# A graph stage taken one batch at a time instead of two, written out without a loop

### Which function is being tuned?

```python
x = x + _L0_ffn_ref(...)                          # two experts' rows, gathered and weighted
x = x + _L1_gnn_ref(_layernorm(x), adj, L1_gnn_weight, L1_gnn_bias)
x = x + _L1_ffn_ref(_layernorm(x), ...)

def _L1_gnn_ref(x, adj, weight, bias):
    ...
    norm_adj = adj * deg_inv_sqrt[:, None] * deg_inv_sqrt[None, :]
    support = jnp.einsum('bni,io->bno', x, weight)
    output = jnp.einsum('nm,bmo->bno', norm_adj, support)
    return output + bias

def _layernorm(x, axis=-1, eps=1e-05):
    m = jnp.mean(x, axis=axis, keepdims=True)
    v = jnp.var(x, axis=axis, keepdims=True)
    return (x - m) / jnp.sqrt(v + eps)
```

### What was edited?

One batch is a block: 8 turns instead of 16, 8 blocks instead of 4, each product with 256 columns in place of 512 but finished in one turn, and the lags of all that follows the product shrink by 8. All turns are written out in a Python loop, with no loop on the chip. VectorE adds epsilon to the variance and the bias to the expert sum; GpSimd keeps the power and the gathers. The tile x3 has two buffers of one tile in place of two of a pair, and one store per tile.

```diff
--- before.py
+++ after.py
@@ -997,33 +997,32 @@
     NT = N // P
     KC = C // P
-    NP2 = T // N // 2
-    TP = 2 * NT
+    NB = T // N
...
-    LAG = dict(sum=3, norm=4, turn=5, support=6, keep=7, product=24, x3=26, norm4=27, turn4=28)
+    LAG = dict(sum=3, norm=4, turn=5, support=6, keep=7, product=16, x3=18, norm4=19, turn4=20)
...
-        x1s = m.sb("x1", [P, 2, TP, C])
+        x1s = m.sb("x1", [P, 2, NT, C])
...
-        x2b = m.sb("x2b", [P, 2, TP, C])
+        x2b = m.sb("x2b", [P, 2, NT, C])
...
-        sup = m.sb("sup", [P, 2, NT, 2, C])
-        x3 = m.sb("x3", [P, 2, 2, C])
+        sup = m.sb("sup", [P, 2, NT, C])
+        x3 = m.sb("x3", [P, 2, C])
...
-        def blocks(eng, body):
-
-            body(0, 0)
-            body(1, 1)
-            with eng.Fori(0, NP2 // 2 - 1) as k:
-                body(k * 2 + 2, 0)
-                body(k * 2 + 3, 1)
-            body(NP2, 0)
-            body(NP2 + 1, 1)
+        def blocks(body):
+
+            for p in range(NB + 3):
+                body(p, p % 2)
...
             def store(p, q, i):
-                n, r = i // 2, i % 2
-                if r == 0:
-                    sp.wait_ge(s_x3, p * TP + i + 2)
-                    sp.dma_start(x3_v[bass.ds(p, 1), n].rearrange("o p q c -> p (o q) c"), x3[:, n % 2]).then_inc(s_st[n % 2], 16)
-                sp.wait_ge(s_xT[1], p * TP + i + 3)
-                sp.dma_start(xT_v[bass.ds(p, 1), r * NT + n].rearrange("o p k n -> p (o k) n"),
+                sp.wait_ge(s_x3, p * NT + i + 1)
+                sp.dma_start(x3_v[bass.ds(p, 1), i].rearrange("o p c -> p (o c)"), x3[:, i % 2, :]).then_inc(s_st[i % 2], 16)
+                sp.wait_ge(s_xT[1], p * NT + i + 3)
+                sp.dma_start(xT_v[bass.ds(p, 1), i].rearrange("o p k n -> p (o k) n"),
                              xT4[:, i % 4, :].rearrange("p (k n) -> p k n", k=KC)).then_inc(s_s[i % 4], 16)
...
             def scale(k, p, i):
 
                 s = i % 2
-                pool.wait_ge(s_mv[k], p * TP + i + 1)
-                pool.sem_inc(s_pt, 1)
-                nc.gpsimd.tensor_scalar(ve[k][:, s:s + 1], mv[k][:, s, 1:2], EPS, None, ALU.add).then_inc(s_ve[k], 1)
-                pool.wait_ge(s_ve[k], p * TP + i + 1)
+                pool.wait_ge(s_ve[k], p * NT + i + 1)
                 nc.gpsimd.tensor_tensor(rstd[k][:, s:s + 1], ve[k][:, s:s + 1], neghalf[:, :], ALU.pow).then_inc(s_rstd[k], 1)
...
-            def after_sum(p, q, i):
-                scale(0, p, i)
...
-                nc.gpsimd.tensor_tensor(x2b[:, q, i, :], x2[:, i % 2, :], bias_bc[:, :], ALU.add).then_inc(s_x2b, 1)
...
             def product(p, q, i):
 
-                n, half = i // 2, i % 2
                 if i == 0:
-                    pe.wait_ge(s_sup, p * TP + TP + 2)
+                    pe.wait_ge(s_sup, p * NT + NT + 2)
                     if isinstance(p, int) and p == 0:
                         pe.wait_ge(s_aT, 16)
-                if half == 0 and not (isinstance(p, int) and p * NT + n < 2):
-                    pe.wait_ge(s_x3, p * TP + 2 * n - 2)
-                for mt in range(half * NT // 2, (half + 1) * NT // 2):
-                    last = nc.tensor.matmul(ps_o[:, n % 2, :], aT[:, mt, n * P:n * P + P],
-                                            sup[:, q, mt, :, :].rearrange("p q c -> p (q c)"), start=(mt == 0), stop=(mt == NT - 1))
-                if half == 1:
-                    last.then_inc(s_po, 1)
+                if not (isinstance(p, int) and p * NT + i < 2):
+                    pe.wait_ge(s_x3, p * NT + i - 1)
+                for mt in range(NT):
+                    last = nc.tensor.matmul(ps_o[:, i % 2, 0:C], aT[:, mt, i * P:i * P + P], sup[:, q, mt, :],
+                                            start=(mt == 0), stop=(mt == NT - 1))
+                last.then_inc(s_po, 1)
...
             def statistics(k, src, p, i):
                 V.bn_stats(st[k][:, i % 2, :], src).then_inc(s_bn[k], 1)
-                dve.wait_ge(s_bn[k], p * TP + i + 1)
+                dve.wait_ge(s_bn[k], p * NT + i + 1)
                 dve.sem_inc(s_tick, 1)
                 V.bn_aggr(mv[k][:, i % 2, :], st[k][:, i % 2, :]).then_inc(s_mv[k], 1)
+                dve.wait_ge(s_mv[k], p * NT + i + 1)
+                V.tensor_scalar(ve[k][:, i % 2:i % 2 + 1], mv[k][:, i % 2, 1:2], EPS, None, ALU.add).then_inc(s_ve[k], 1)
...
                 statistics(0, x2[:, s, :], p, i)
+                if i == 0 and isinstance(p, int) and p == 0:
+                    dve.wait_ge(s_c, 32)
+                V.tensor_tensor(x2b[:, q, i, :], x2[:, s, :], bias_bc[:, :], ALU.add).then_inc(s_x2b, 1)
 
             def add_graph(p, q, i):
 
-                n, r = i // 2, i % 2
-                if r == 0:
-                    dve.wait_ge(s_po, p * NT + n + 1)
-                    dve.wait_ge(s_st[n % 2], p * (8 * NT) + 16 * (n // 2 + 1))
-                dve.wait_ge(s_x2b, p * TP + r * NT + n + 3)
...
+                dve.wait_ge(s_po, p * NT + i + 1)
+                dve.wait_ge(s_st[i % 2], p * (8 * NT) + 16 * (i // 2 + 1))
+                dve.wait_ge(s_x2b, p * NT + i + 1)
```

More of the change, by code:

```diff
@@ L1009, in graph_phase @@
         ident = m.sb("ident", [P, P])
-        neghalf = m.sb("neghalf", [P, 1])
-        x1s = m.sb("x1", [P, 2, TP, C])
-        gi = m.sb("gi", [P, 2, 2, TP], I32)
-        wt = m.sb("wt", [P, 2, 2, TP])
+        x1s = m.sb("x1", [P, 2, NT, C])
+        gi = m.sb("gi", [P, 2, 2, NT], I32)
+        wt = m.sb("wt", [P, 2, 2, NT])
         gat = m.sb("gat", [P, 4, 2, C])
@@ L1026, in graph_phase @@
         mv = [m.sb(f"mv{k}", [P, 2, 2]) for k in range(2)]
+        neghalf = m.sb("neghalf", [P, 1])
         ve = [m.sb(f"ve{k}", [P, 2]) for k in range(2)]
@@ L1038, in graph_phase @@
         block = ctx.enter_context(nc.Block())
-        x1_v = x1_d.rearrange("(b q t p) c -> b p (q t) c", p=P, q=2, t=NT)
-        x3_v = x3_d.rearrange("(b q t p) c -> b t p q c", p=P, q=2, t=NT)
-        xT_v = xn4T_d.rearrange("k p (b i n) -> b i p k n", n=P, i=TP)
-        def blocks(eng, body):
-            body(0, 0)
-            body(1, 1)
-            with eng.Fori(0, NP2 // 2 - 1) as k:
-                body(k * 2 + 2, 0)
-                body(k * 2 + 3, 1)
-            body(NP2, 0)
-            body(NP2 + 1, 1)
+        x1_v = x1_d.rearrange("(b t p) c -> b p t c", p=P, t=NT)
+        x3_v = x3_d.rearrange("(b t p) c -> b t p c", p=P, t=NT)
+        xT_v = xn4T_d.rearrange("k p (b i n) -> b i p k n", n=P, i=NT)
+        def blocks(body):
+            for p in range(NB + 3):
+                body(p, p % 2)
         def item(p, slot, u, step):
-            back, i = divmod(LAG.get(step, 0) - u + TP - 1, TP)
-            i = TP - 1 - i
-            if isinstance(p, int) and not 0 <= p - back < NP2:
+            back, i = divmod(LAG.get(step, 0) - u + NT - 1, NT)
+            i = NT - 1 - i
+            if isinstance(p, int) and not 0 <= p - back < NB:
                 return None
@@ L1064, in body @@
             def body(p, slot):
-                for u in range(TP):
+                for u in range(NT):
                     for name, step in steps:
@@ L1069, in body @@
                             step(*what)
-            blocks(eng, body)
+            blocks(body)
         @block.sync
@@ L1084, in load @@
             def load(p, q, i):
-                if i == TP - 1 and not (isinstance(p, int) and p + 2 >= NP2):
-                    sp.wait_ge(s_x2, p * TP + TP)
+                if i == NT - 1 and not (isinstance(p, int) and p + 2 >= NB):
+                    sp.wait_ge(s_x2, p * NT + NT)
                     sp.dma_start(x1s[:, q], x1_v[bass.ds(p + 2, 1)].rearrange("o p t c -> p (o t) c")).then_inc(s_x[q], 16)
             def store(p, q, i):
-                n, r = i // 2, i % 2
-                if r == 0:
-                    sp.wait_ge(s_x3, p * TP + i + 2)
-                    sp.dma_start(x3_v[bass.ds(p, 1), n].rearrange("o p q c -> p (o q) c"), x3[:, n % 2]).then_inc(s_st[n % 2], 16)
-                sp.wait_ge(s_xT[1], p * TP + i + 3)
-                sp.dma_start(xT_v[bass.ds(p, 1), r * NT + n].rearrange("o p k n -> p (o k) n"),
+                sp.wait_ge(s_x3, p * NT + i + 1)
+                sp.dma_start(x3_v[bass.ds(p, 1), i].rearrange("o p c -> p (o c)"), x3[:, i % 2, :]).then_inc(s_st[i % 2], 16)
+                sp.wait_ge(s_xT[1], p * NT + i + 3)
+                sp.dma_start(xT_v[bass.ds(p, 1), i].rearrange("o p k n -> p (o k) n"),
                              xT4[:, i % 4, :].rearrange("p (k n) -> p k n", k=KC)).then_inc(s_s[i % 4], 16)
@@ L1099, in _ @@
             for q in range(2):
-                sp.wait_ge(s_st[q], 16 + 16 * NP2 * NT // 2)
+                sp.wait_ge(s_st[q], 16 + 16 * NB * NT // 2)
             for q in range(4):
-                sp.wait_ge(s_s[q], 16 + 16 * NP2 * TP // 4)
+                sp.wait_ge(s_s[q], 16 + 16 * NB * NT // 4)
         @block.gpsimd
         def _(pool):
-            pool.sem_inc(s_x2b, 2)
```

(55 more changed lines are left out.)

### What did one profiled run look like?

How to read it: one execution, slowest core, us unless ns; L and a number is a source line. 1 busy time by engine, 2 the same in 40 slices (tenths; PEclk the granted TensorE clock), 3 DMA queues, 4 the chain that set the end, 5 groups by cost and what they waited for, 6 DMA issues and landing times. The chain is left out here.

```text
span 5643.7 us, 99009 instructions
## 1 busy us (share of the span) xinstructions
PE 4702.3 (83%) x27368; PEld 3627.9 (64%) x27368; DVE 3861.5 (68%) x5055; ACT 3793.8 (67%) x7537; POOL 3649.3 (65%) x3248
## 2 busy tenths in 40 slices
PE   7887236999688778888889889888898899888987
PEld 5776135777444356676766767767667677676676
DVE  7777500111255378978888888788888897888887
ACT  4555002222111288889889889899889898888996
POOL 1111071000477168888888889888888898888898
PEclk9998568999789989999999999999999999999999
DMA  3112302211343122232332222322323233223232
GB/s 137 48 49 55 116 24 93 66 64 43 103 108 83 55 74 87 79 91 78 91 91 80 89 90 81 90 78 89 88 80 94 79 91 91 78 87 90 80 92 76
DMA packets 323628, 459.89 MB, mean 81 GB/s; under 512 B 56718, under 2 KB 170127, under 8 KB 321904
## 3 DMA queue, kind: packets, MB, share of 16 engines
q1 hardware_dynamic: 310768, 432.56, 25.1%
q0 software_dynamic: 12288, 20.80, 1.7%
HBM read 385.60 MB, written 80.41 MB: 83 GB/s over the span
## 5 line engine op out<-in xcount | busy, mean ns | idle before, releaser
L1800 POOL TENSOR_TENSOR mb_hC<-mb_h,mb_C 128x512 f32<-128x512 f32 x2048 | 2626.2, 1314 | 485.0 <-PE mb_ps_y L1547 461.3
L1547 PE MATMUL mb_ps_y<-mb_ident,mb_hC 128*128 128x128 f32 x8192 | 1238.2, 279 | 16.8 <-POOL mb_hC L1800 16.2
L1929 ACT ACTIVATE mb_dA<-mb_delta,mb_A 128x512 f32<-128x512 f32 x1664 | 1175.8, 715 | 105.5 <-DVE mb_h L2092 101.4
L1897 ACT ACTIVATE mb_X<-mb_duT,mb_Bt 128x256 f32<-128x256 f32 x2496 | 1161.7, 499 | 0.1
L1528 PE MATMUL mb_ps_d<-mb_ident,mb_X 128*128 128x128 f32 x4992 | 875.8, 286 | 287.2 <-DVE mb_h L2092 237.2
L2092 DVE TENSOR_TENSOR_SCAN mb_h<-mb_dA,mb_hl,mb_ps_d 128x512 f32<-128x512 f32 x832 | 1020.4, 1263 | 101.9 <-PE mb_ps_d L1530 64.2
L1528 PEld LDWEIGHTS mb_ps_d<-mb_ident,mb_X 128*128 128x128 f32 x4992 | 613.9, 145 | 713.4 <-DVE mb_h L2092 432.0
L2092 DVE TENSOR_TENSOR_SCAN mb_h<-mb_dA,mb_ps_d 128x512 f32<-128x512 f32 x832 | 974.3, 1204 | 118.2 <-PE mb_ps_d L1530 94.8
L1547 PEld LDWEIGHTS mb_ps_y<-mb_ident,mb_hC 128*128 128x128 f32 x8192 | 988.8, 145 | 68.9 <-issue 34.8
L1530 PE MATMUL mb_ps_d<-mb_diagB,mb_duT 128*128 128x128 f32 x3328 | 667.4, 283 | 8.8 <-issue 8.8
L1530 PEld LDWEIGHTS mb_ps_d<-mb_diagB,mb_duT 128*128 128x128 f32 x3328 | 525.9, 199 | 0.0
(11 more groups left out here) (244 smaller groups left out, 7448.5 us busy)
## 6 DMA issues: line engine op xcount, KB each, us to landing
mb_C<-mb_BC_dram SPq DMA_DIRECT2D x1024, 256.0 KB, 3.3
ex_w<-in_L_ffn_w_dram SPq DMA_DIRECT2D x16, 1024.0 KB, 10.6
mb_B<-mb_BC_dram SPq DMA_DIRECT2D x48, 256.0 KB, 3.5
xg_dram<-att_zero SPq DMA_DIRECT2D x4, 2456.0 KB, 19.3
ex_xg<-xg_dram SPq DMA_DIRECT2D x8, 1152.0 KB
y_dram<-ex_o SPq DMA_DIRECT2D x72, 128.0 KB, 1.7
att_x<-in_x_dram SPq DMA_DIRECT2D x8, 1024.0 KB, 5.5
x_dram<-att_x SPq DMA_DIRECT2D x64, 128.0 KB, 1.7
```

The source lines that it names most:

```text
L1547: last = T_.matmul(ps_y[:, i, q * P:q * P + P], hC[:, m % RC, q * P:q * P + P], ident[:, :], is_transpose=True, start=False, stop=(s == NS ...
L1800: G(hC[:, m % RC, :], h[:, m % RH, :], Cb[:, s % NC, :], ALU.mult).then_inc(s_hc, 1)
L1897: S(X[:, (g * 2 * NZ + n) % RX, q, :], duT[:, turned(g, p), q, :], ACT.Copy, scale=Bt[:, hf, q, s:s + 1]).then_inc(s_xa, 1)
L1929: S(dA[:, m % RA, :], delta[:, g * NI + t, :], ACT.Exp, scale=A[:, g * NI + t, s:s + 1]).then_inc(s_da, 1)
```

### How long did it take before?

| what | before |
|---|---|
| time, median of 3 (lowest to highest) | 5641.85 us (5640.15 to 5651.86) |
| the profiled execution: its time / its span | 5645.54 us / 5643.7 us |
| mean granted TensorE clock over the span | 0.922 |
| busy share: TensorE, VectorE, ScalarE, GpSimd | 83%, 68%, 67%, 65% |
| graph stage: first expert sum starts | at 1489.63 us |
| first and last product with the adjacency | at 1575.2 us and 1914.7 us |
| last graph sum x3 starts | at 1918.7 us |
| the last layer's first matmul | at 1935.96 us |

### What did the forecast say?

The prediction took one ring through product, store landing and graph sum to bound the graph stage: 593 us against 425, so +168, less 4 for the load, about 45 for the clock, +208 in all: 5850 us, range 5760 to 5990.

### Did it help?

New time over old: 1.0487, so slower.

The kernel after takes 5932.76 us (median of 4, 5898.27 to 5958.3), against 5646.85 us for the kernel before in the same comparison. The ratio is 1.0487, 95% interval 1.0438 to 1.0535: slower by 286 us.

The account below looks back on a forecast made before the run.

Parts of the forecast that it names:

- Direction: Whole kernel: slower, chance 0.92; faster had 0.05, within 0.2% had 0.03.
- the ring that set the time: Graph stage: product, transposes, support, copy, store landing and graph sum close on themselves, 8.7 us a middle turn, 7.1 at the end.
- The shorter start: Graph stage's turns from the first sum on: 21 become 13, 85 us fall to 47; halved first load may give 4.
- The clock: Graph stage: idle TensorE gets a lower clock, partly lifted again by the product's own load; about 45 us more.
- 593 us at full clock: Graph stage after the change: 47 us of start, 48 middle turns of 8.7 and 18 end turns of 7.1.
- 425 us for the kernel before: Graph stage of the kernel before, the time that the 593 us were set against, giving +168 us.
- The handshake: Middle turn by itself: VectorE gains about 1.2 us, GpSimd loses 0.6, norm returns to 0.41; hardly moves, 6.4 us.
- case for a faster kernel: Graph stage: landing and same-turn wait hide, turns stay 6.4 and 3.65 us, shorter fill wins: 5633 us, chance of faster 0.05.

### Why was the prediction right, and where its sizes were off?

**The cause.** Taking one batch at a time made the kernel 286 us slower because it took the slack out of the waits around the product with the adjacency. In each turn, the pass in which every engine does each of its steps once, the product of a tile waits for a graph sum of the same turn instead of one of a turn before, and it stands first in TensorE's turn; everything behind it (transposes, support, second transposes, and through them the copy, the store and the next graph sum) waits with it. Such a chain that comes back to its own start is a ring, and a turn cannot be shorter than it. With the product moved to the end of TensorE's turn, and nothing else, the kernel took 5656 us beside 5660 for the kernel before: the slowdown was gone. With two batches kept and all the rest of the change made, it took 5619 us, so none of the loss is in that rest. The 38 us between these two are what one batch at a time still costs, net, with the better order; the trace has them in waits for the store and in ScalarE's wait, once a batch, for the last product of the batch two back (74.4 us idle in 6 waits).

**Direction and the ring that set the time: right. A second ring: missed.** The forecast said that one ring closes, through the product, the copy and the landing of the store, of 8.7 us in a middle turn (one with every step) and 7.1 at the end, where no new tile starts, both at full clock. In the trace three turns at full clock with all steps of that ring took 8.67 and 8.68 us (from 1628.68 and 1959.65) and 8.35 (from 2048.54), and with TensorE kept busy by extra matmuls the end turns took 7.3. The graph sum waited for a landing store, as forecast. But the forecast had no wait of the norm for TensorE's transposes, and there the norm waited 3.13 us where it had waited for GpSimd before. This is a second ring: graph sum, product, transposes, norm, expert sum, next graph sum, of 7.6 us at full clock. It is the shorter one and hid behind the first; with four x3 tiles instead of two, which takes the landing out, the kernel still took 5758 us. The forecast's sum has no term for it. The shorter start was right: 46.4 us forecast as 47, and the first sum 5 us earlier, forecast as 4.

**The clock: right in kind, mis-sized.** The forecast added 45 us for products at a lower clock. The 1024 instructions of the products were busy for 347.0 us; 64 products at the 3.72 us of one at full clock are 238, so the clock took 109. The prediction supposed that the product's own load would lift the clock again; it did so only in the course of most products (5.4 us in the middle turns, 6.6 at the end), and behind the next wait of 3.3 us all but five ran in part at the lower level again. That TensorE's idle time was behind it was shown by filling it: with five more matmuls in each turn the end turns took 7.3 us instead of 10.2, with 1.00 granted, and the kernel took 5883 us instead of 5933. The Trainium skill, TensorE: Matmul & The Clock Gate, in its section on HAM oscillation, describes the same course for a kernel whose matmuls pause for a transfer in every pass, each burst beginning at the lower clock again; the trace agrees but for those five products, with 0.67 granted at the end, where each turn has one burst and one pause.

**A term that was left out.** Five turns took 14.2 to 14.7 us instead of 10.0, 22 us in all. In each, the 1 MB load of a next batch was issued 0.5 us ahead of the store that the graph sum waited for, and the sum came 5.7 to 7.8 us after the store's issue instead of 1.9. With four x3 tiles instead of two no such turn was left. The rule in the Trainium skill's DMA: Bandwidth & Descriptors, under Rules for kernel authors, is to issue a DMA early and to wait on its semaphore late; here the change shortened just that distance, and the trace agrees, with 2.26 us of waiting for the landing in an end turn and none with four tiles.

**The sum.** Forecast: 593 us at full clock and 45 for the clock, 638. Measured from the first expert sum to the last graph sum: 46.4 + 514.7 + 144.6 = 706. Less 109 for the clock and 22 for the loads that is 575, 18 less than the 593, about what 48 middle turns save at 8.35 us instead of 8.7. The forecast set its 593 against 425 us for the kernel before, where the same stretches of the trace are 429, which by itself made its slowdown 4 us too large. So the point of the forecast, 5850, lay 83 us too low mainly through the clock (64 more than forecast) and the loads, with 13 us more in the last layer, whose code is the same.

**The handshake: wrong in sign.** The forecast said that a middle turn bound by VectorE and GpSimd, which wait for each other over the norm's statistics, would go from 6.06 to 6.4 us with epsilon and bias on VectorE. In the kernel before with only that done and the turns written out, it went to 5.58, and the kernel took 5619 us instead of 5660. Three small operations had been priced at 1.2 us, where their durations are 0.15, 0.15 and 0.41. Epsilon and bias of the expert sum in fact held VectorE for 0.40, and the second epsilon replaced a longer step through GpSimd: the norm's wait for rstd fell from 2.02 to 1.20 us. The miss had no part in the time after, where the ring was the limit; it set the time that the forecast gave to its case for a faster kernel (5633 us) too little below the time before. The Trainium skill's GPSIMD Engine Reference, under Engine selection, has GpSimd about twice as slow for elementwise work on two inputs; the trace agrees roughly, as the bias addition of 128x256 took 0.72 us there and 0.41 on VectorE, 1.75 times.

**What stays open.** Moving the two operations and writing out the loop were run together, not one by one; that the gain is that of the two operations is argued from the shorter turns and not shown. More than two buffers for the product's result were not tried, nor four x3 tiles together with the product at the end of the turn. Of the 109 us put down to the clock, the products got back 82 in the kernel with the extra matmuls (264.8 us busy instead of 347.0), and the stage 59; the 109 itself is a sum over durations.

### What carries over to other kernels?

When the size of a step in a software pipeline is halved, count for every wait how many turns back the thing it waits for lies, before and after: two buffers of a pair of tiles let the store lie two turns back, two buffers of one tile put it into the same turn, and a wait that reaches into the same turn closes a ring through everything that stands behind it in that engine's order. Look for every ring and not only the longest, write each out and add it up; the longest sets the turn, whatever the busy shares say. The cheapest cure can be the order: put the instruction that must wait last in its engine's turn, and what others need first.

### What did the runs show of the hardware?

- A TensorE that waits 3.3 us in each turn of about 10 stayed between its two clock levels for hundreds of microseconds (0.79 to 0.87 of full speed in the middle, 0.67 at the end). With 2.5 us of idle time in turns of 7.6 to 9.2 us it was granted 0.91, and with 1.2 us in turns of 7.3 us, 1.00. The wait alone did not decide it: five products behind 3.3 to 3.4 us of waiting ran at 1.00 throughout.
- Splitting each 512-column matmul in two of 256 cost TensorE little: before, 8 instructions of 512 columns took 3.60 us, after, 16 of 256 took 3.72.
- A 128 KB store normally landed in 1.8 us, and the instruction waiting for it started 1.9 us after its issue. Behind a 1 MB load issued 0.5 us before the store, it started 5.7 to 7.8 us after the store's issue.
- The norm on VectorE took 0.75 us beside GpSimd's bias addition and 0.41 to 0.47 in most turns where that ran on VectorE itself; in a few it took 0.58 beside the preparation of a gather.
